# Weight casts and the turned tokens' high halves moved from ScalarE and VectorE to GpSimd's casting transfers

## What was changed

ScalarE no longer makes `xhi` in either span, and no longer casts piece 2. VectorE no longer casts piece 1. GpSimd issues casting transfers for all of these: once w_proj has landed, `xhi` of span 0, then the bf16 copies of pieces 1 and 2, and `xhi` of span 1 after its eight transfers of `h`. The subtractions for `xlo` of span 0 go from GpSimd to VectorE, between two steps of its setup. TensorE's projections now wait for ScalarE's copy to `xnT` by the count of banks read.

```diff
-    def to_bf16(act, p):
-        act.wait_ge(ld_gu[p], 16)
-        nc.scalar.copy(wb[p], stage[p]).then_inc(wb_ready[p], 1)
+    def to_bf16_sent(pool, p):
+        pool.wait_ge(ld_gu[p], 16)
+        nc.gpsimd.dma_start(wb[p], stage[p]).then_inc(wb_ready[p], 16)
...
-        engine.wait_ge(wb_ready[p], 1)
+        engine.wait_ge(wb_ready[p], 16 if p else 1)
...
@@ GpSimd
-            def low_turned(s):
-                for k in range(KD):
-                    evacuated(pool, ("turn", s, k))
-                    nc.gpsimd.tensor_tensor(g.xlo[:, k, :], g.xnT[:, k, :], g.xhi[:, k, :], ALU.subtract).then_inc(xlo_ready, 1)
+            def high_turned(s):
+                evacuated(pool, ("turn", s, KD - 1))
+                nc.gpsimd.dma_start(g.xhi[:, :, :], g.xnT[:, :, :]).then_inc(xhi_cast, 16)
...
             norm_root(0, 1)
-            pool.wait_ge(setup.quantised[0], 1)
-            low_turned(0)
+            pool.wait_ge(setup.ld_gu[2], 16)
+            high_turned(0)
+            for p in range(1, 3):
+                setup.to_bf16_sent(pool, p)
             setup.value_bias(pool)
             setup.small_products(pool)
...
+                if s == 0:
+                    high_turned(1)
...
@@ ScalarE
-                nc.scalar.copy(g.xnT[:, k, :], bank_of(tile)).then_inc(xnT_ready, 1)
-                if k == KD - 1:
-                    for kk in range(KD):
-                        nc.scalar.copy(g.xhi[:, kk, :], bank_of(("turn", s, kk))).then_inc(act_read, 1)
+                nc.scalar.copy(g.xnT[:, k, :], bank_of(tile)).then_inc(act_read, 1)
...
             take_conv(0, 5)
-            setup.to_bf16(act, 2)
             setup.small_loaded(act)
...
@@ VectorE
             def low_turned(s):
+                dve.wait_ge(xhi_cast, 16 * (s + 1))
                 for k in range(KD):
-                    evacuated(dve, ("turn", s, k))
                     nc.vector.tensor_tensor(g.xlo[:, k, :], g.xnT[:, k, :], g.xhi[:, k, :], ALU.subtract).then_inc(xlo_ready, 1)
...
             setup.straight_through(dve, nc.vector, 0)
-            setup.to_bf16_early(dve, 1)
             setup.keep(dve, 1)
             setup.signed_scale(dve, 1)
             setup.rates(dve)
             step_sizes(0)
             convolve_pair(0)
+            low_turned(0)
             setup.straight_through(dve, nc.vector, 1)
...
@@ TensorE
-                pe.wait_ge(xnT_ready, KD * (tile[1] + 1))
+                evacuated(pe, ("turn", tile[1], KD - 1))
```

More of the change, by code:

```diff
@@ L625, in one_sequence @@
     act_read, dve_read = sem("act_read"), sem("dve_read")
-    xnT_ready, xlo_ready = sem("xnT_ready"), sem("xlo_ready")
+    xhi_cast, xlo_ready = sem("xhi_cast"), sem("xlo_ready")
     dt_act, dt_ready, acum_ready, acum_stored = sem("dt_act"), sem("dt_ready"), sem("acum_ready"), sem("acum_stored")
@@ L1788, in project_steps @@
                 ring_free(pe, tile)
-                pe.wait_ge(xnT_ready, KD * (s + 1))
+                evacuated(pe, ("turn", s, KD - 1))
                 for k in range(KD):
```

## The program it belongs to

```python
xn = layernorm(x)                                   # [2, 1024, 256]
x = x + mamba2(xn, W_in, conv_w, ...) + ffn0(xn)    # layer 0
xn = layernorm(x)
x = x + attention(xn, ...) + ternary_ffn(xn, ...)   # layer 1

def ffn0(x):
    w = w_fp32.astype(bfloat16)                     # w_gate_up [2048, 256], w_proj [256, 1024]
    scale = clip(mean(abs(w) by groups of 64), 1e-8)
    q = clip(round(w / scale), -1, 1)
    wq = w + (q * scale - w)                        # in bf16
    gate, up = split(x @ wq_gu.T)
    return rms_norm(silu(gate) * up) @ wq_p.T
```

## Where the time went without the edit

| what | value |
| --- | --- |
| profiled execution, its own time | 243.22 us |
| span of its slowest core | 241.5 us (the cores: 238.6 to 241.5) |
| TensorE busy | 209.1 us, 87% |
| VectorE busy | 203.5 us, 84% |
| ScalarE busy | 170.2 us, 70% |
| GpSimd busy | 53.2 us, 22% |
| DMA, mean busy share by slices of 6.04 us | 6999924024... |
| w_proj load issued | at 8.26 us |
| VectorE's two subtractions for `xlo` of span 1 | 1.28 us from 75.96 |
| GpSimd's two subtractions for `xlo` of span 0 | 3.64 us from 23.93 |
| ScalarE's two casts to `xhi` in span 1 | 1.08 us from 70.38 |
| first `swiglu` product on TensorE | at 50.41 us |
| VectorE's first read of an `up` tile | at 54.13 us |

### Its profile

One profiled execution on the slowest core, in us unless ns is written; L12 is line 12 of the kernel. 1 busy time (PEld: TensorE's weight loads), 2 busy tenths in 40 slices (PEclk: granted clock), 3 DMA queues, 4 the chain that ended last, 5 costly groups with the idle time before them and its releaser, 6 DMA issues. The chain is left out here.

```text
span 241.5 us, 4890 instructions; the slowest of 8 cores (238.6 to 241.5 us)
## 1 busy us (share of the span) xinstructions
PE 209.1 (87%) x1702; PEld 128.0 (53%) x1702; DVE 203.5 (84%) x433; ACT 170.2 (70%) x333; POOL 53.2 (22%) x69
## 2 busy tenths in 40 slices
PE   0055998998999998788999999999989889989893
PEld 0032433444364657576444677688855556555552
DVE  0489999996879999999989999999878968979712
ACT  2199999799689999079788799972156465545561
POOL 3220529203210023142202210535423200000000
PEclk9997988899999999999999999999999999999999
DMA  6999924024422020202000002129902992000000
GB/s 132 281 302 266 272 69 175 0 90 65 65 47 87 2 88 4 88 3 86 1 3 0 3 6 83 34 66 126 111 6 71 123 116 27 3 23 6 1 5 22
DMA packets 13973, 17.85 MB, mean 74 GB/s; under 512 B 2870, under 2 KB 11894, under 8 KB 13686
## 3 DMA queue, kind: packets, MB, share of 16 engines
q1 hardware_dynamic: 12796, 16.48, 30.1%
q0 software_dynamic: 1152, 1.05, 2.8%
HBM read 12.25 MB, written 0.29 MB: 52 GB/s over the span
## 5 line engine op out<-in xcount | busy, mean ns | idle before, releaser
L1781 PE MATMUL mm<-xnT,win 128*128 128x512 f32 x80 | 38.3, 623 | 0.9 <-DVE x L1314 0.9
L1803 PE MATMUL mm<-xparts,wguT 128*128 128x512 f16 x128 | 28.8, 379 | 0.0
L1781 PEld LDWEIGHTS mm<-xnT,win 128*128 128x128 f32 x80 | 15.3, 200 | 18.1 <-issue 16.4
L910 ACT ACTIVATE arena_b<-arena_b,dtok 128x128 f32<-128x128 f32 x64 | 20.3, 410 | 0.0
L1803 PEld LDWEIGHTS mm<-xparts,wguT 128*128 128x128 bf16 x128 | 12.1, 98 | 15.4 <-issue 1.5
L1389 DVE CUSTOM_DVE_ANT_0 hacc<-mm,mask 128x512 bf16<-128x512 f32 x25 | 16.7, 680 | 2.5 <-PE mm L1883 2.5
L820 POOL TENSOR_TENSOR arena_d<-arena_d 128x256 f32<-128x256 f32 x7 | 6.6, 940 | 50.7 <-ACT arena_d L1191 50.7
L2128 PE MATMUL bank_s<-xs_mem,arena_c 128*32 128x128 f32 (+3 forms) x384 | 15.8, 255 | 1.7 <-DVE zs_mem L1708 0.7
L507 PE MATMUL bank_t<-xs_mem,pairs 128*128 128x512 bf16 x3 | 1.6, 544 | 17.4 <-ACT xs_mem L481 17.4
L1271 DVE SCALAR_TENSOR_TENSOR arena_a<-arena_a,cw 128x512 f32<-128x512 f32 x21 | 16.1, 769 | 0.5
L1869 PE MATMUL mm<-wo,arena_b 128*128 128x256 f32 x64 | 15.1, 385 | 0.0
(11 more groups left out here) (269 smaller groups left out, 549.3 us busy)
## 6 DMA issues: line engine op xcount, KB each, us to landing
arena_b<-acum_d SPq DMA_DIRECT2D x8, 512.0 KB, 3.9
arena_c<-in_w_gate_up SPq DMA_DIRECT2D x2, 1024.0 KB, 11.8
arena_a<-arena_a SPq DMA_DIRECT2D x12, 128.0 KB, 5.9
arena_b<-arena_a SPq DMA_DIRECT2D x12, 128.0 KB, 6.8
win<-in_W_in SPq DMA_DIRECT2D x1, 1312.0 KB, 15.7
x<-in_u SPq DMA_DIRECT2D x2, 512.0 KB, 9.6
arena_a<-in_w_proj SPq DMA_DIRECT2D x1, 1024.0 KB, 19.3
arena_c<-h POOLq DMA_DIRECT2D x8, 128.0 KB, 2.3
```

The source lines that it names most:

```text
L910: nc.scalar.activation(g.decay[c % 2][:, h, :], g.bca[c % 2][:, h, :], ACT.Relu, scale=-1.0, bias=g.dtok[:, cc, h:h + 1]).then_inc(decay_r ...
L1781: last = nc.tensor.matmul(bank_of(tile)[0:cols, :], g.win[:, k, c0:c0 + cols], g.xnT[:, k, :], start=(k == 0), stop=(k == KD - 1))
L1803: last = nc.tensor.matmul(bank_of(tile), g.wguT[:, k, col:col + P], part[:, k, :], start=(k == 0 and part is g.xhi), stop=(k == KD - 1 and ...
```

## Forecast, written ahead of the run

The setup's engine chain was taken as the bound: TensorE's second group sums wait for ScalarE's sizes, then run nearly without a gap. -0.95 - 0.2 + 0.15 = -1.0 us gave 242.9 us, range 241.4 to 244.8.

## On the chip

Run time went up by 2.4%.

The kernel with the change took 249.34 us (median of 11 runs, 247.64 to 256.8) against 243.33 us (10 runs, 242.82 to 244.22): a ratio of 1.0238 with a 95% interval of 1.0211 to 1.0264. It is slower by 2.4%, where 242.9 us was forecast. The profiled execution took 248.75 us; its cores' spans are 243.5 to 247.0 us, on average 245.4 against 240.0 before.

The account below looks back on a forecast made before the run.

Parts of the forecast that it names:

- ScalarE's group sizes of piece 1 would start 0.95 us sooner: Setup: 1.12 us of casts leave ScalarE ahead of these sizes, so they start at 17.70 instead of 18.65; counted -0.95 us.
- this gain would be kept: TensorE, from its second group sums to the first `swiglu` product at 50.41 us: nearly no gap, so the gain stays.
- The new wait: Setup: VectorE waits for the transfers; piece 1 lands at 35, wanted at about 35.1, so it costs little; sum has +0.15.
- strongest bad case: 512 KB transfers take 6 us, piece 1 lands at 38.5, VectorE's first `up` read is some 2 us later: 245.9 us.
- The size of a transfer: Landing times in the setup: 128 KB in 2.3 us, 512 KB in 3.4 us; `xhi` landed at 31.5, piece 1 at 35.
- are nearly through by 30 us: Setup's loads: w_proj lands at about 27.6 us and the loads are nearly done by 30 us.
- the cast of piece 2 on ScalarE was worth nothing: Setup: removing this cast gains nothing, since ScalarE waits 1.19 us for TensorE's tap sum behind it.
- VectorE would start its convolution sooner: Setup: VectorE loses a 1.22 us cast, gets about 1.28 us of subtractions, but starts sooner as GpSimd no longer disturbs it.
- The 0.2 us counted for span 1: Span 1: ScalarE saves 1.08 us at 70.38, but TensorE is busy there, so only 0.2 us was counted.

## Looking back

### Why the prediction was wrong

The main cause of the measured outcome: the casting transfers issued when w_proj has landed are in flight when SP's small stores of the step sizes' running sums go out, and delay these stores and the broadcast behind them, which feeds ScalarE's decays. From the issue of the stores to that of the broadcast it took 9.1 us instead of 3.6 (mean of the cores), the broadcast went out 6.4 us later (39.9 against 33.4), ScalarE idled 8.2 us ahead of its first decay exponents on the slowest core, and the first feed-forward product started 3.9 us later. It is shown by two runs. The kernel before with nothing but two such transfers of 512 KB added, which nobody reads, took 248.08 us, a ratio of 1.0204 of the 1.0238 of the whole change. With the same two transfers sent behind the broadcasts it took 242.74 us, beside 242.28 us of the kernel before (one execution each; by the mean span of the cores at the usual clock, 239.7 against 239.8).

Point by point:

- The prediction said that ScalarE's group sizes of piece 1 would start 0.95 us sooner. That was right: they start 0.94 us after the copies of the turned tokens instead of 1.90, and TensorE still had the gain in its last product ahead of the feed-forward part (46.7 us instead of 47.6, means of the cores). That this gain would be kept because TensorE runs almost without a gap from there on was the step that failed: behind that product TensorE waited 6.65 us on the slowest core. A chain without gaps shows what is critical now, and not how near the other inputs are. The decays' input, by way of memory, was such an input. In the kernel before, on the slowest core, the broadcast was issued at 35.38 us and took about 4.3 us to land, 0.7 us ahead of the decays' start at 40.42, and behind the decays ScalarE had 1.2 us to spare at the tap sum. So there was room for a delay of about 2 us, not of 6.4.
- The new wait was looked for in the wrong place. The forecast named VectorE's wait for piece 1 as the only cost of the transfers, at 0.15 us, and took 245.9 us as the strongest bad case. VectorE did wait, 2.96 us for the high halves on the slowest core, where they landed near 34.7 us instead of the forecast 31.5; its use of piece 1 came at 37.27 us instead of 35.1. This isn't the cause: with no transfer that VectorE reads, only the two unread ones, most of the loss was there, and in the change itself core 1, whose VectorE waited for none of the transfers, had a span of 244.3 us against 239.0 before.
- The size of a transfer was taken from a row of 128 KB transfers that went out about 2 us apart, with little else in flight (2.3 us to land). A piece of 512 KB was put at 3.4 us. In the change the two took 8.0 and 10.0 us to land, among the last loads and one another. Issued at 43 us behind the broadcasts, two transfers of the same bytes took 4.5 and 6.3 us. That the loads "are nearly through by 30 us" was too early: on the slowest core before, the last of them was issued at 29.60 and took 5.0 us to land. The DMA engines were busy 46% of the stretch from 30 to 40 us there, and 82% on the slowest core after.
- That the cast of piece 2 on ScalarE was worth nothing, as ScalarE waited for TensorE's tap sum behind it, was right when read from the profile before. Its 512 KB transfer cost more than nothing: with that transfer beside the high halves' the mean span was 242.8 us, and 240.05 us with the high halves' alone, where ScalarE casts piece 2 (VectorE casts piece 1 in both).
- That VectorE would start its convolution sooner was right, and the running sums were ready sooner with it, at 26.7 us instead of 29.8 (means of the cores). Nothing was gained by it. SP was still handing over the setup's loads, and issued the stores 4.1 us after the sums were made, where it had issued them at once (0.1 us).
- The 0.2 us counted for span 1 didn't come: from the turning of its tokens to the end the core means are 173.3 us before and after.
- About 1.5 us of the loss is of another kind and was in no term. TensorE idled 6.65 us ahead of the first feed-forward product on the slowest core. Its granted clock, 1.00 when it stopped, was 0.50 from 51 to 57 us and 1.00 again from 58 us, against 1.00 from 50 to 60 us for the same core before. The 32 products that began at 54.51 took 8.62 us, where the slowest core before needed 7.21. The way from the first of them to the turning of span 1's tokens took 19.5 us instead of 18.0 (means of the cores).

How the stores come to wait is settled only in part. The transfers are issued by GpSimd and the stores by SP. The Trainium skill, page "DMA: Bandwidth & Descriptors", section "Issuing engines are not separate DMA queues", says that DMAs from SP, ScalarE and GpSimd run on the same 16 DMA engines and interleave. The traces agree: GpSimd's transfers delay both loads and stores of SP's queue (the bias load ahead of the stores took 10.7 us instead of 5.0). The same page, section "Queues, rings and completion order", says that an engine goes round between its queues packet by packet. By that alone a store of a few KB should wait little for the other queue. Here it took 9.1 us from the stores' issue to the broadcast's, and 3.6 without the transfers.

Two things in the traces bear on this. One is that SP itself was held: handing over the four stores took 6.47 us instead of 1.69 on the slowest cores (5.0 instead of 1.5 as means), and 5.06 us of it were one store, with no wait between them in the program. The other is that in each of the eight kernels the last load ahead of the stores in SP's queue landed, as the mean of the cores, only 0.4 to 0.7 us before the broadcast was issued: at 33.1 us in the kernel before and at 39.2 in the change. The stores came through together with what stood ahead of them. That fits a queue whose loads are slowed and whose stores follow them, and it fits a common delay of both just as well. Sending the two last bias loads behind the broadcasts, instead of ahead of the stores, left 249.19 us, so it isn't those two. Whether the earlier loads in SP's queue, GpSimd's way of feeding the engines, or the path to on-chip memory held them wasn't tried.

### What to carry to other kernels

Before work is moved to a transfer, list every other transfer in flight at that time, the few-KB ones above all, and ask who waits for them. Here the casting transfers' price was paid by such small ones and hardly by their reader. Two transfers of the same bytes were free once they were issued behind the whole chain of stores and broadcasts; one that was held only until the stores had landed met the broadcast instead, and its kernel's cores stayed 1.8 us above the kernel before (241.6 against 239.8). And take a transfer's time from a row with as much traffic around it as it will have.

### What the runs showed of the hardware that was not expected

- The more bytes GpSimd's transfers cast ahead of four 4 KB stores, the longer it took from the stores' issue to the broadcast that waits for them: 3.6 us with none, 5.5 with 256 KB, 7.1 with 768 KB, 7.7 with 1024 KB and 9.1 with 1280 KB (output bytes; the sources are float32, twice that). The kernels differ in other ways too: with 1280 KB and stores issued 2.0 us earlier it took 10.8.
- Two casting transfers of 512 KB, issued together, landed in 4.5 and 6.3 us with little else running, and in 7.0 and 10.0 us among the setup's loads.
- Handing over four small stores cost SP 6.47 us in place of 1.69, in a stretch (30 to 35 us) in which the profile has the DMA engines busy nearly all the time. So an engine that only issues can be held as well.
- A TensorE idle for 6.65 us came back at a granted clock of 0.50 (restart at 54.51 us, 0.50 until 57, 1.00 from 58 us), which made the feed-forward products take 269 ns each (8.62 us for 32) instead of 225 (7.21 us for 32 on the slowest core before).
